# First tokens in three loads on two queues, the first weights' low part on GpSimd, maximum rows issued by the sync engine, pair 0 placed head by head

## The edit

The first tokens come in three loads: tiles 0 to 1 and 2 to 3 on the sync engine's queue, tiles 4 to 7 on ScalarE's; VectorE's statistics wait for each piece. The low part of the first weights (`w_lo` of pair 0's k and q) is computed by GpSimd behind the two roots and no longer by VectorE. Pair 0's placements are issued head by head: all of head 0, with a semaphore of its own, then head 1; step 0 waits for head 0 alone. The DMA of each maximum row is issued by the sync engine, in its own order, and no longer by ScalarE. The second half of the output is stored in two tiles, each behind its own last addition. The other lines of the diff adapt semaphore counts.

```diff
+LOADED = (0, HT, QT)
...
 def sync_program(sp):
     for i in range(2):
-        sp.dma_start(xb[:, QT * i:QT * (i + 1), :], dram["x"][:, QT * i:QT * (i + 1), :]).then_inc(s_x[i], 16)
+        c = slice(HT * i, HT * (i + 1))
+        sp.dma_start(xb[:, c, :], dram["x"][:, c, :]).then_inc(s_x[i], 16)
...
-    place_q_high(0)
-    place_k_high(0)
-    place_q_low(0)
-    place_k_low(0)
-    place_k_high(1)
+    def place_row(pair, h):
+        sp.wait_ge(s_mr, ROWS_AT[pair, h] + 1)
+        sp.dma_start(q_max[HEAD:HEAD + 1, pair % STACKS, h, :], mrow[:, pair % 2, h, :]).then_inc(s_row[h], 16)
+
+    for h in range(2):
+        place_q_high(0, [h])
+        place_k_high(0, [h])
+        place_q_low(0, [h])
+        place_k_low(0, [h])
+    place_k_high(1, [0])
+    place_row(0, 0)
+    place_k_high(1, [1])
     place_q_high(1)
     place_q_low(1)
     place_k_low(1)
     for g in range(TOTAL):
         use = through_bank7(g)
+        if use and use[0] == "rows":
+            place_row(use[1], use[2])
...
         if a == 0:
             sp.wait_ge(s_cb, EXPERTS)
+            sp.dma_start(out[:, 0:HT, :], xb[:, 0:HT, :]).then_inc(s_out[0], 16)
         else:
-            sp.wait_ge(s_last, HT)
-        sp.dma_start(out[:, HT * a:HT * (a + 1), :], xb[:, HT * a:HT * (a + 1), :]).then_inc(s_out[a], 16)
+            for t in range(HT):
+                sp.wait_ge(s_last, t + 1)
+                sp.dma_start(out[:, HT + t, :], xb[:, HT + t, :]).then_inc(s_out[1], 16)
...
 # TensorE, scores(g)
-        if g == FIRST_USE[pair]:
+        if g == 0:
+            pe.wait_ge(s_first, FIRST_HEAD)
+        if g == FIRST_USE[pair, 1 if pair == 0 else 0]:
+            pe.wait_ge(*stacks_placed(pair))
             pe.wait_ge(*second_stacks_placed(pair))
...
 def scalar_program(act):
+    act.dma_start(xb[:, QT:KT, :], dram["x"][:, QT:KT, :]).then_inc(s_x[2], 16)
...
     # rows_of_max
     nc.scalar.activation(mrow[:, pair % 2, h, :], psum[0:QT, 7, 0:P], ACT.Copy,
                          bias=HEADROOM / SCALE, scale=-1.0).then_inc(s_mr, 1)
-    act.wait_ge(s_mr, i + 1)
-    act.dma_start(q_max[HEAD:HEAD + 1, pair % STACKS, h, :], mrow[:, pair % 2, h, :]).then_inc(s_row[h], 16)
...
 # GpSimd
     first_root(0)
     first_root(1)
-    pool.wait_ge(s_w0l, 1)
+    pool.wait_ge(s_w0h, 1)
+    nc.gpsimd.tensor_tensor(w_lo[:, 0:2, 0:P], stage[:, 0:2, 0:P], w_hi[:, 0:2, 0:P],
+                            ALU.subtract).then_inc(s_w0l, 1)
...
 # VectorE
     normalise(0)
     normalise(1)
-    dve.wait_ge(s_w0h, 1)
-    nc.vector.tensor_tensor(w_lo[:, 0:2, 0:P], stage[:, 0:2, 0:P], w_hi[:, 0:2, 0:P],
-                            ALU.subtract).then_inc(s_w0l, 1)
```

More of the change, by code:

```diff
@@ L265, in high_half @@
             return ap.bitcast(BF16).rearrange("p (n two) -> p n two", two=2)[:, :, 1]
-        s_x = [sem(f"x_loaded{i}") for i in range(2)]
+        s_x = [sem(f"x_loaded{i}") for i in range(3)]
         s_w0, s_w0r = sem("pair0_kq_weights_loaded"), sem("other_first_weights_loaded")
@@ L293, in build_program @@
         s_mx, s_red = sem("max_scores_ready"), sem("tile_max_done")
+        s_first = sem("first_head_placed")
         s_mt, s_mr = sem("max_transposed"), sem("max_rows_ready")
@@ L350, in placed_before, with in_first_head @@
             return pair // STACKS + 1
+        def in_first_head(pair):
+            return 1 if pair % STACKS == 0 else 0
         def stacks_placed(pair):
-            return s_kq[pair % STACKS], 16 * 8 * placed_before(pair)
+            return s_kq[pair % STACKS], 16 * (8 * placed_before(pair) - 4 * in_first_head(pair))
         def second_stacks_placed(pair):
-            return s_lo1[pair % STACKS], 16 * 2 * placed_before(pair)
+            return s_lo1[pair % STACKS], 16 * (2 * placed_before(pair) - in_first_head(pair))
+        FIRST_HEAD = 16 * 5
         def proj_bank(i):
@@ L393, in sync_program, with stack_signal, place_k_high, place_k_low @@
                 sp.dma_start(b2_sb[r:r + EXPERTS, :], dram["b2"]).then_inc(s_small, 16)
-            def place_k_high(pair):
+            def stack_signal(pair, h):
+                return s_first if (pair, h) == (0, 0) else s_kq[pair % STACKS]
+            def place_k_high(pair, heads=range(2)):
                 b = pair % STACKS
                 sp.wait_ge(s_phi, PROJ_AT[pair, "k1"] + 1)
-                for h in range(2):
+                for h in heads:
                     r = slice(h * HEAD, (h + 1) * HEAD)
-                    sp.dma_start(k_stack[0:HEAD, b, h, :], k_nat[r, pair % 2, 0, :]).then_inc(s_kq[b], 16)
-                    sp.dma_start(k_stack[HEAD:P, b, h, :], k_nat[r, pair % 2, 0, :]).then_inc(s_kq[b], 16)
-            def place_k_low(pair):
+                    for half in range(2):
+                        sp.dma_start(k_stack[half * HEAD:(half + 1) * HEAD, b, h, :],
+                                     k_nat[r, pair % 2, 0, :]).then_inc(stack_signal(pair, h), 16)
+            def place_k_low(pair, heads=range(2)):
                 b = pair % STACKS
@@ L408, in place_k_low, with place_q_high, place_q_low @@
                 sp.wait_ge(*low_done((pair, "k1")))
[L409 to L413, removed]
+                for h in heads:
+                    sp.dma_start(k_one[0:HEAD, b, h, :], k_nat[h * HEAD:(h + 1) * HEAD, pair % 2, 1, :]
+                                 ).then_inc(s_first if (pair, h) == (0, 0) else s_lo1[b], 16)
+            def place_q_high(pair, heads=range(2)):
                 b = pair % STACKS
                 sp.wait_ge(s_phi, PROJ_AT[pair, "q"] + 1)
-                for h in range(2):
+                for h in heads:
                     high = q_nat[h * HEAD:(h + 1) * HEAD, pair % 2, 0, :].unsqueeze(1).to_broadcast([HEAD, 2, QUERIES])
-                    sp.dma_start(q_both[0:HEAD, b, h, :, :], high).then_inc(s_kq[b], 16)
-            def place_q_low(pair):
+                    sp.dma_start(q_both[0:HEAD, b, h, :, :], high).then_inc(stack_signal(pair, h), 16)
+            def place_q_low(pair, heads=range(2)):
                 b = pair % STACKS
                 sp.wait_ge(*low_done((pair, "q")))
-                for h in range(2):
-                    sp.dma_start(q_stack[HEAD:P, b, h, :],
-                                 q_nat[h * HEAD:(h + 1) * HEAD, pair % 2, 1, :]).then_inc(s_kq[b], 16)
-            place_q_high(0)
-            place_k_high(0)
-            place_q_low(0)
-            place_k_low(0)
-            place_k_high(1)
+                for h in heads:
+                    sp.dma_start(q_stack[HEAD:P, b, h, :], q_nat[h * HEAD:(h + 1) * HEAD, pair % 2, 1, :]
+                                 ).then_inc(stack_signal(pair, h), 16)
+            def place_row(pair, h):
[9 more added lines that the diff above has]
+            place_k_high(1, [1])
             place_q_high(1)
@@ L457, in sync_program @@
                     sp.wait_ge(s_cb, EXPERTS)
+                    sp.dma_start(out[:, 0:HT, :], xb[:, 0:HT, :]).then_inc(s_out[0], 16)
                 else:
-                    sp.wait_ge(s_last, HT)
-                sp.dma_start(out[:, HT * a:HT * (a + 1), :], xb[:, HT * a:HT * (a + 1), :]).then_inc(s_out[a], 16)
-            for a in range(2):
-                sp.wait_ge(s_out[a], 16)
+                    for t in range(HT):
+                        sp.wait_ge(s_last, t + 1)
+                        sp.dma_start(out[:, HT + t, :], xb[:, HT + t, :]).then_inc(s_out[1], 16)
+            sp.wait_ge(s_out[0], 16)
+            sp.wait_ge(s_out[1], 16 * HT)
         def project(pe, what):
@@ L842, in projection_high @@
                     act.wait_ge(*stacks_placed(pair - 2))
+                if pair == 2:
+                    act.wait_ge(s_first, FIRST_HEAD)
                 if (pair, piece) == (2, "k0"):
@@ L1096, in statistics @@
                 tiles = range(QT * i, QT * (i + 1))
-                dve.wait_ge(s_x[i], 16)
                 for t in tiles:
+                    if t in LOADED:
+                        dve.wait_ge(s_x[LOADED.index(t)], 16)
                     ins = nc.vector.bn_stats(st[:, t, :], xb[:, t, :])
@@ L1124, in projection_low @@
                     return
+                if pair == 2:
+                    dve.wait_ge(s_first, FIRST_HEAD)
                 if pair >= 2:
```

## The program it belongs to

```python
n = layernorm(x)                                   # eps 1e-5
q, k, v = (einsum('bsd,dhk->bshk', n, W) + b for W, b in ((Wq, bq), (Wk, bk), (Wv, bv)))   # 16 heads of 64
attn = softmax(einsum('bqhk,bshk->bhqs', q, k) / 8)
o = einsum('bqhk,hkd->bqd', einsum('bhqs,bshk->bqhk', attn, v), Wo) + bo
x = x + layernorm_with_gamma_beta(n + o)           # eps 1e-3
m = layernorm(x)
r = top2_of_softmax(m @ Wr + br)                   # 8 experts, renormalised
x = x + sum_e r[e] * (relu(m @ W1[e] + b1[e]) @ W2[e] + b2[e])   # hidden size 512
```

## Where the time went without the edit

| what | value |
|---|---|
| time, median of 3 runs | 234.41 us (233.97 to 234.56) |
| the profiled execution's own time | 235.09 us |
| its span on the slowest core (core 0) | 233.5 us; the other cores 231.5 to 232.7 |
| busy: TensorE, VectorE, GpSimd, ScalarE | 97%, 75%, 75%, 63% |
| chain that ended last | TensorE 87%, VectorE 4%, sync queue 2%, DMA 2%, issue 2%, ScalarE 1% |
| granted TensorE clock, core 0 | 0.999 |
| issue to landing, median: k_one 128 KB, q low part 64 KB | 2.4 us, 2.0 us |

### Its profile

How to read it: one execution, slowest core, us unless ns; L and a number is a source line. 1 busy time by engine, 2 the same in 40 slices (tenths; PEclk the granted TensorE clock), 3 DMA queues, 4 the chain that set the end, 5 groups by cost and what they waited for, 6 DMA issues and landing times.

```text
span 233.5 us, 8464 instructions; the slowest of 8 cores (231.5 to 233.5 us)
## 1 busy us (share of the span) xinstructions
PE 225.3 (97%) x3046; PEld 167.7 (72%) x3046; DVE 175.1 (75%) x316; ACT 146.8 (63%) x223; POOL 174.1 (75%) x140
## 2 busy tenths in 40 slices
PE   6988889999999999999999999999999999999995
PEld 6922456566666756666675667689999989899995
DVE  2879659778888788888888889974768758856433
ACT  3276575676576666766857667466636467676771
POOL 5479789997667878496784968896993776976662
PEclk9999999999999999999999999999999999999999
DMA  4965744525507333560610350000000000000000
GB/s 123 257 200 139 169 106 114 182 70 136 182 3 173 90 128 70 135 180 6 163 42 1 75 135 3 0 3 3 3 3 3 4 3 3 0 3 28 3 3 22
DMA packets 11063, 17.32 MB, mean 74 GB/s; under 512 B 2040, under 2 KB 6160, under 8 KB 11024
## 3 DMA queue, kind: packets, MB, share of 16 engines
q1 hardware_dynamic: 10896, 16.77, 27.4%
q10 hardware_dynamic: 128, 0.02, 0.1%
HBM read 7.06 MB, written 0.26 MB: 31 GB/s over the span
## 4 chain that ended last, share of the span: by engine, by line
PE 87%; DVE 4%; SPq 2%; issue 2%; DMA 2%; ACT 1%; DVEq 0%; POOL 0%; POOLq 0%; ACTq 0%
PE psum L557 12%; PE psum L553 12%; PE psum L519 10%; PE psum L596 7%; PE psum L594 7%; PE psum L598 7%; PE psum L495 4%; PE psum L767 2%; PE psum L769 2%; PE psum L744 2%; PE psum L768 2%; PE psum L740 2%; PE psum L741 2%; PE psum L481 2%; PE psum L532 2%
## 5 line engine op out<-in xcount | busy, mean ns | idle before, releaser
L1053 POOL TENSOR_TENSOR probs_lo<-probs 128x1024 f16<-128x1024 f32 x48 | 97.0, 2032 | 31.1 <-ACT probs L899 30.1
L1139 DVE TENSOR_REDUCE mcol<-psum 128x1 f32<-128x1024 f32 x64 | 77.4, 1220 | 11.6 <-PE psum L519 11.3
L899 ACT ACTIVATE probs<-psum 128x1024 f32<-128x1024 f32 x64 | 65.5, 1025 | 31.0 <-PE psum L553 27.3
L594 PE MATMUL psum<-v_ext,probs 128*128 128x65 f16 x512 | 53.7, 193 | 0.0
L596 PE MATMUL psum<-v_ext,probs 128*128 128x64 f16 x512 | 53.7, 195 | 0.0
L598 PE MATMUL psum<-v_ext,probs_lo 128*128 128x65 f16 x512 | 53.5, 191 | 0.0
L594 PEld LDWEIGHTS psum<-v_ext,probs 128*128 128x128 bf16 x512 | 47.8, 97 | 5.7
L596 PEld LDWEIGHTS psum<-v_ext,probs 128*128 128x128 bf16 x512 | 47.6, 97 | 5.5
L598 PEld LDWEIGHTS psum<-v_ext,probs_lo 128*128 128x128 f16 x512 | 47.6, 99 | 0.0
L557 PE MATMUL psum<-q_both,k_stack 128*128 128x512 f16 (+1 forms) x160 | 38.1, 336 | 0.8 <-DMA k_one<-k_nat 0.8
L1071 POOL TENSOR_TENSOR h_lo<-h 128x256 f16<-128x256 f32 x49 | 31.1, 647 | 10.1 <-ACT h L937 9.4
(11 more groups left out here) (124 smaller groups left out, 424.9 us busy)
## 6 DMA issues: line engine op xcount, KB each, us to landing
stage<-late SPq DMA_DIRECT2D x9, 512.0 KB, 5.3
k_stack<-k_nat SPq DMA_DIRECT2D x32, 128.0 KB, 2.4
q_both<-q_nat SPq DMA_DIRECT2D x16, 128.0 KB, 2.4
k_one<-k_nat SPq DMA_DIRECT2D x16, 128.0 KB, 2.4
stage<-w_rest SPq DMA_DIRECT2D x3, 384.0 KB, 7.9
q_both<-q_nat SPq DMA_DIRECT2D x16, 64.0 KB, 2.0
xb<-x SPq DMA_DIRECT2D x2, 256.0 KB, 3.5
stage<-w_first SPq DMA_DIRECT2D x3, 128.0 KB, 4.6
```

Of the source, the lines that this page charges most:

```text
L594: pe.matmul(o, ph, v[:, 0:HEAD + 1], start=(kt == 0 and t == 0), stop=False, skip_group_check=True)
L899: nc.scalar.activation(probs[:, g % RING, :], unit_banks(("scores", g)).rearrange("p a b -> p (a b)"), ACT.Exp, scale=SCALE).then_inc(s_ex ...
L1053: nc.gpsimd.tensor_tensor(probs_lo[:, g % RING, :], p, high_half(p), ALU.subtract).then_inc(s_lop, 1)
L1139: nc.vector.reduce_max(mcol[:, pair % 2, h, t:t + 1], unit_banks(("max", m)), AX.XY).then_inc(s_red, 1)
```

## Measured

New time over old: 1.0096, so slower.

The kernel became slower: 236.91 us against 234.55 us (medians of 6 runs each), ratio 1.0096 with a 95% interval of 1.007 to 1.0123. In the profiled executions the slowest core's span rose from 233.5 to 234.7 us. Core 0 had been an outlier in the profiled execution before: the other seven ended between 231.5 and 232.7 us, and after the change all eight lie between 233.9 and 234.7. The middle core lost 2.46 us.

| start of | before | after | difference |
|---|---|---|---|
| first projection | 10.70 | 11.46 | +0.76 |
| exp of step 4 | 31.81 | 32.52 | +0.71 |
| exp of step 24 | 83.88 | 84.53 | +0.65 |
| exp of step 48 | 146.23 | 147.13 | +0.89 |
| experts' first relu | 182.68 | 183.66 | +0.98 |

What follows compares the result with a forecast made beforehand. TensorE, busy 97% of the span, was taken to set the time nearly everywhere; only a few early waits and the program's end could give. Sum: 234.4 - 0.4 - 0.7 = 233.3 us, range 232.4 to 234.3.

Steps and rivals of the forecast that it cites:

- What comes before the first projection stays where it is: Start of the kernel: earlier token loads and the weights' low part on GpSimd gain nothing; warm-up products hold TensorE until 9.46 us.
- Half of the 0.8 us wait for head 1's placement: First scores: placing head by head removes this TensorE wait, but the maximum row then limits; 0.4 us won.
- the slower case that the prediction feared: First scores: row or head 1's last placement lands 2 us later, giving 234.8 us; slower by over 0.3% had chance 0.09.
- The wait of 0.7 us for VectorE at 31 us: TensorE's wait before a projection, traced to ScalarE's issue of the row delaying step 2's exp; all 0.7 us won.
- The tail: Last store, split in two: the second tile's wait behind the first's 0.35 us issue cancels the smaller transfer's saving; 0.

## Afterwards

### Why the prediction was wrong

**The outcome and its main cause.** Forecast were 233.3 us, 1.1 us less than before; measured were 236.91 against 234.55 us, 0.96% more. The largest cause is where the change moved instructions, not what it made them do. VectorE stands still for 0.3 to 0.5 us at every 128th instruction of its program, and the sync engine for about 0.4 us at two that are 128 apart. The change added and removed a few, so that such places fell on a maximum of pair 0, on two low parts of the context that TensorE waits for, and between the two last stores. Taking away two of the added VectorE waits, met long before, gave TensorE 0.27 us back at 135 us and 0.61 at 184 us; adding two such waits to the unchanged kernel took 0.26 and 0.61 us from it and raised its time from 234.98 to 235.70 us. Adding four met waits to the sync engine of the changed kernel, with both stores in place, cut the stretch from the last addition to the end from 3.28 to 2.51 us, against 2.43 before, and moved the stall to the store of the first half. These make about 1.65 of the 2.46 us that the middle one of the eight cores lost (0.27 + 0.61 + 0.77). The stall at the third maximum of pair 0 cost another 0.27 us on six of the eight cores; no run took it away alone. The prediction had no term for any of this.

**"What comes before the first projection stays where it is" failed.** It rested on warm-up products that hold TensorE until 9.46 us, read on core 0 alone, and on the first four normalised tiles alone; it took for granted that the tokens come no later. The first projection stands behind the transposes of all eight tiles, so the second group of four sets its time. That group came later for two reasons. With three loads the tiles 2 and 3 landed at 5.18 us in the median, behind the 256 KB on ScalarE's queue, where tiles 0 to 3 had landed together at 4.26, and VectorE began the second group about 0.4 us or more later. The Trainium skill, "DMA: Bandwidth & Descriptors", section "Queues, rings and completion order", says that a DMA engine takes turns between the queues that have work for it; by that rule, a second queue takes bandwidth from the urgent piece, and this trace agrees, since the later tiles landed first on all eight cores. Moving the first weights' low part to GpSimd then slowed VectorE's four normalised tiles from 1.12 to 1.38 us, on every core. The Trainium skill, "GPSIMD Engine Reference", section "Key points", says that GpSimd shares its interfaces to the on-chip memory with VectorE and contends with VectorE instructions in a two-port mode or with two inputs from it; the two durations agree with contention, but which kind of instruction these are no run shows. Together the median first projection came 0.76 us later (some 0.65 by the average over all kernels with either start). With the loads put back alone it came at 11.17 us instead of 11.46.

**"Half of the 0.8 us wait for head 1's placement" came on core 0 and was lost elsewhere.** On core 0 TensorE won all of the 0.8 us. In the profiled execution the other seven cores had no such wait, and two of them now waited 0.5 and 0.7 us for the maximum row. So the row did become the limit, as the prediction feared: with the rows and the placement by heads alone the first scores waited 1.1 to 1.6 us for the row on four cores, on one of them behind placements on the same queue that held the sync engine for 2.88 us. That version ran at 235.37 us, 0.2% slower than before, for which a stall of ScalarE that cost 0.28 us at 135 us on every core is to blame as well. In the slower case that the prediction feared the mechanism was right, and its size and the number of cores that it hit were not; its own sum, moreover, gives 234.7 us (234.4 + 1 - 0.7) and not 234.8. Core 0's wait is also no accident of one core: in 29 of 30 other executions of the kernel before, some core, not always the same, ended between 233.0 and 233.7 us. Whether this wait makes them late is not shown.

**The wait of 0.7 us for VectorE at 31 us went, as forecast.** It was 0.5 us on the other cores, and it is 0 in the changed kernel on all eight. The forecast put the late exp behind it, 1.16 us, down to ScalarE's issue of the row alone; the issue was 0.59 us of it, and 0.37 was a stall of ScalarE at its instruction 59, which the changed kernel still has. The issue's part was enough. This is the one gain that held on all cores.

**The tail was put at 0 and cost 0.85 us.** A second issue behind the first of 0.35 us was counted, not a lag of 0.37 us more between wait and issue and a later landing. With one store the stretch from the last addition was 2.49 us, and with the sync engine's instructions shifted by four 2.51, so the split itself costs no more than about 0.08 us.

**What stays open.** That the stalls at every 128th instruction are the fetch of the program is likely, from packets of about 8 KB on the queue marked "instruction", but was not tried by itself. Why the second store also lands 0.3 us later behind the stall is not shown. Which of the runs' executions lost most to the late row can't be read, since only one of each was profiled. Whether the second queue or the smaller pieces delayed the tokens was not tried apart.

### What to carry to other kernels

When a small edit changes the number of instructions of an engine, look at the lines that idle "by issue" and at their positions before explaining anything else: a wait that is met at once can cost 0.6 us somewhere far away, and a few idle waits ahead can give it back. Read the waits of several cores; a wait that only the slowest core shows is worth no more than its distance to the next. Leave a short and urgent transfer in front on a queue of its own: put behind 128 KB placements, the 1 KB row was late by up to 1.6 us. Do not start a less urgent load on a second queue beside it: here the later 256 KB of tokens landed ahead of the 128 KB that were needed first.

### What the runs showed of the hardware

VectorE lost 0.40 to 0.44 us at instructions 59 and 315 and some 0.3 us at 443 of the changed kernel, ScalarE 0.37 us at 59 before and after, and the sync engine 0.44 us at 76 before and 0.37 us at 204 after. The Trainium skill, "Runtime: NRT & Kernel Launch", section "Instruction fetch mechanics", says that an engine's program is streamed in blocks of 16 KiB, 256 instructions, and that crossing a block is mostly hidden. Here the distance is 128 instructions and the packets on the smaller instruction queue have about 8 KB; the measurement decides. If the stalls are such crossings, they were hidden here only where the engine waited or worked anyway.

The stall of VectorE at 184 us did more than its own length: with it, GpSimd's `h_lo` started first, and VectorE's `probs_lo` took 1.57 us instead of 1.22.

Four normalised tiles took VectorE 1.38 us instead of 1.12 beside a GpSimd subtraction of 0.67 us.

A packet of about 16 KB on the other instruction queue took 1.76 us on one core, and 128 KB placements that were in flight landed in 4.1 us instead of 2.4. That the one caused the other is not shown.
